# Attention in a graph and mixture-of-experts network: ScalarE copies transposed probabilities first, then normalizes rows

## The edit

On ScalarE, in each turn of this stage, the two copies of transposed probabilities are put ahead of the normalization of the rows. Operations, waits and buffers are the same.

```diff
                     def turn(s, parity):
-                        if has(s, -1) or has(s, 2):
-                            normalize(s - 1, 1 - parity)
                         if has(s, 0):
                             for half in range(2):
                                 act.wait_ge(probsT_ps.sem, probsT_ps.at(s, half + 1))
                                 a.activation(probsT[:, 4 * half:4 * half + 4], ps[:, HEADS + half], ACT.Copy).then_inc(probsT_sb.sem, 1)
+                        if has(s, -1) or has(s, 2):
+                            normalize(s - 1, 1 - parity)
                         here = [n for n, ahead in enumerate((-1, 2)) if has(s, ahead)]
```

## The computation

```python
q, k, v = (split_heads(h @ W.T + b) for W, b in ((Wq, bq), (Wk, bk), (Wv, bv)))   # 8 heads of 32
scores = jnp.where(adj == 0, -inf, einsum('bhqd,bhkd->bhqk', q, k) * scale)
out = einsum('bhqk,bhkd->bhqd', softmax(scores), v) @ Wo.T + bo
...
x = x + _L1_gnn_ref(_layernorm(x), adj, ...)      # this attention, 64 graphs of 128 rows
x = x + _L1_ffn_ref(_layernorm(x), ...)           # router: top 2 of 32 experts, then the experts
```

## Where the time went without the edit

| | |
|---|---|
| median of three runs | 4621.52 us (4612.35 to 4639.29) |
| the profiled execution's own time | 4604.68 us |
| its span | 4602.9 us |
| busy: PE, DVE, ACT, POOL | 78%, 59%, 36%, 39% |
| normalizing x3n on ScalarE | first 3547.9 us, last 4174.9 us |

### Its profile

The page is one execution under the profiler, slowest core; times in us unless marked ns, Lnnn a source line. Parts: engine busy times, 40 slices in busy tenths (PEclk is TensorE's granted clock), DMA queues, the critical chain, the costliest instruction groups (busy, mean ns, idle before and its releaser), DMA issues. The chain is left out here.

```text
span 4602.9 us, 187025 instructions
## 1 busy us (share of the span) xinstructions
PE 3579.2 (78%) x74352; PEld 2599.9 (56%) x74353; DVE 2723.8 (59%) x8453; ACT 1666.3 (36%) x4580; POOL 1809.9 (39%) x2149
## 2 busy tenths in 40 slices
PE   6888888888888884388888888888885888886940
PEld 4666555555566553256655656555553666665830
DVE  5655555566665553767676676766332666664633
ACT  2444343344444441123332223322222767662210
POOL 2333222222333222745454454544112555551036
PEclk8888888888888887599999999989887999998975
DMA  2333333333333334255655556455443111113544
GB/s 81 106 108 112 120 122 110 112 111 108 106 106 111 119 121 136 77 162 163 186 146 175 165 158 189 146 151 147 144 136 73 54 52 55 50 51 104 190 155 148
DMA packets 686611, 559.87 MB, mean 122 GB/s; under 512 B 231680, under 2 KB 587136, under 8 KB 686464
## 3 DMA queue, kind: packets, MB, share of 16 engines
q1 hardware_dynamic: 674176, 524.76, 37.5%
q0 software_dynamic: 12288, 33.57, 2.1%
HBM read 295.47 MB, written 262.67 MB: 121 GB/s over the span
## 5 line engine op out<-in xcount | busy, mean ns | idle before, releaser
L534 PE MATMUL a_ps<-a_wqkvg,a_x1nT 128*128 128x512 f32 x1024 | 544.6, 694 | 0.0
L694 POOL TENSOR_TENSOR a_rnorm<-a_ss,minus_half 128x16 f32<-128x16 f32 x64 | 185.6, 2900 | 647.3 <-DVE a_ss L859 647.3
L1489 ACT ACTIVATE c_uu<-c_ps 128x128 f32<-128x128 f32 x512 | 141.3, 276 | 801.4 <-PE c_ps L1268 801.4
L534 PEld LDWEIGHTS a_ps<-a_wqkvg,a_x1nT 128*128 128x128 f32 x1024 | 225.6, 227 | 269.1 <-issue 269.1
L1570 POOL TENSOR_TENSOR c_decay<-c_far,c_to_end 128x384 f32<-128x384 f32 (+2 forms) x192 | 149.5, 804 | 456.0 <-DVE c_q_mix L1673 397.4
L1251 PE MATMUL c_ps<-c_uu,c_k_mix 32*32 32x64 f32 x12288 | 266.2, 238 | 63.5 <-ACT c_uu L1489 45.6
L687 POOL TENSOR_TENSOR a_rstd<-a_var,minus_half 128x2 f32<-128x2 f32 x64 | 44.5, 695 | 588.7 <-DVE a_var L744 588.7
L635 ACT ACTIVATE a_tanh<-a_ps 128x512 f32<-128x512 f32 x256 | 152.1, 594 | 316.3 <-PE a_ps L534 316.3
L1251 PEld LDWEIGHTS c_ps<-c_uu,c_k_mix 32*32 32x32 f32 x12288 | 175.2, 113 | 135.3 <-issue 135.2
L577 PE MATMUL a_ps<-a_pT,a_qk 128*128 128x256 f32 x1024 | 237.5, 385 | 0.0
L1061 DVE TENSOR_TENSOR b_x_sys<-b_x_sys,b_prod_d 128x93 f32<-128x93 f32 (+15 forms) x248 | 225.3, 909 | 3.4
(11 more groups left out here) (361 smaller groups left out, 9435.6 us busy)
## 6 DMA issues: line engine op xcount, KB each, us to landing
scratch_kqT<-a_kqT SPq DMA_DIRECT2D x128, 512.0 KB
c_kqT<-scratch_kqT SPq DMA_DIRECT2D x128, 512.0 KB, 4.1
scratch_vs<-a_vs SPq DMA_DIRECT2D x64, 512.0 KB
c_vs<-scratch_vs SPq DMA_DIRECT2D x128, 256.0 KB, 4.3
c_far<-scratch_reach SPq DMA_DIRECT2D x256, 96.0 KB, 2.2
e_tile_x<-scratch_sorted_x SPq DMA_DIRECT2D x160, 128.0 KB, 2.1
scratch_sorted_y<-e_tile_y SPq DMA_DIRECT2D x40, 512.0 KB, 3.0
scratch_gate<-a_gate SPq DMA_DIRECT2D x64, 256.0 KB
```

What stands on the lines that cost most here:

```text
L534: last = mm(ps[:, u, bank], x1nT[:, u, k], wqkvg[:, n, k], start=k == 0, stop=k == 1)
L694: chain.done(g.tensor_tensor(rnorm[:, u], ss[:, u], c["minus_half"][:, 0:2 * H], ALU.pow))
L1489: a.activation(uu[:, t, block_cols(k)].rearrange("p (g d) -> p g d", d=DK), solved[:, k], ACT.Copy).then_inc(uu_ready.sem, 1)
```

## Measured

New time over old: 1.0167, so slower.

The changed kernel takes 4701.27 us, median of 4 runs (4695.27 to 4703.93); the kernel before takes 4620.27 us (4612.35 to 4639.29). The ratio is 1.0167, with a 95% interval of 1.0134 to 1.0200. That is 81 us slower: the forecast direction, 23 us more than the 4678 us predicted and 1.3 us above the stated range.

What follows compares the result with a forecast made beforehand. The prediction took the attention stage's turn as bound by one loop through several engines, none busy throughout; bothT 0.9 us later in 63 turns adds 57 us to 4602.9 us, with 4678 us predicted, range 4655 to 4700.

Steps and rivals of the forecast that it cites:

- the loop: Attention stage: one loop through several engines, none busy throughout, in turns of about 9.5 us; bothT 0.9 us later each turn.
- ScalarE's wait for the shift: ScalarE, attention stage: the 2.67 us wait hides none of the copies, so the normalization starts 0.99 us later.
- TensorE's transposes of the normalized rows: Attention stage, ahead of bothT: they run while ScalarE has nothing to do, 0.75 us with the gaps.
- the turn is late by as much: Attention stage: any lateness of ScalarE's copy into bothT delays the whole turn equally, 0.9 us.
- Weighing the values: TensorE, attention stage: it comes behind the rows' transposes and gains nothing.
- The term for the order: Attention stage: bothT 0.9 us later in each of 63 turns, 57 us in all.
- The way to the other side: Probabilities transposed 1 us ahead of the shift: both copies fit ScalarE's wait, about 4615 us; within 0.5% had 0.10.

## Review

### Why the prediction was right about the direction and too low by a third

**The main cause: in every turn ScalarE's copy of the transposed rows (bothT) comes 0.9 us later, and the turn is 0.8 us longer. That is 50 us of the 83.** Both kernels were run with useless transposes put into TensorE's wait for the normalized rows, four per turn in the old order and fourteen in the new one, so that none of the middle 54 turns had half clock. The stage then took 608.5 us in the old order and 658.6 us in the new one: 50.1 us, with 9.73 and 10.53 us per turn. By the medians of the whole kernel (4593.76 and 4652.41 us) it is 58.7 us; an estimate from the intervals of the two ratios gives this difference some 15 us either way, so 50 is not told from 59. The prediction had argued it from the loop: shift, normalization, rows' transposes, bothT, sig_e, routing, next shift. It forecast 0.9 us per turn and 57 us. The turn is longer by 0.80 and not 0.86 to 0.90 us because 0.05 us of the delay comes back between bothT and ScalarE's routing step sig_e.

**The two parts of that delay were as forecast.** ScalarE's wait for the shift was to hide none of the copies. In the changed trace the copies start 0.23 us behind the shift, and the normalization 1.20 us behind it; before it was 0.18. And TensorE's transposes of the normalized rows were to run with nothing to do on ScalarE meanwhile. ScalarE's copy into bothT, from the views of groups over 500 us of the stage, of the kernel before and of the changed one (busy time and mean ns of one, then idle time ahead of it):

```profile
L2158 ACT ACTIVATE d_bothT<-d_ps 128x512 f32<-128x512 f32 x50 | 29.7, 595 | 0.0
```

```profile
L2158 ACT ACTIVATE d_bothT<-d_ps 128x512 f32<-128x512 f32 x44 | 26.3, 597 | 35.0 <-PE d_ps L2046 35.0
```

That is 35.0 / 44 = 0.80 us per turn. It is a new wait in place of a copy that had run there. The Trainium skill, PSUM — Partial Sum Buffer, "Engine vs sequencer instructions", states that ScalarE's queue is strictly first in, first out; the trace agrees: the normalization had its shift at 3992.09 and started behind the copies at 3993.29, and the exponentials, whose maxima VectorE had ready at 3992.99, stayed behind bothT until 3995.62 while ScalarE stood idle.

With one of the two copies put back behind the normalization, the turn at full clock was 9.98 us and the kernel took 4630.3 us. So 0.55 us of the 0.80 came back with half of the change undone. The normalization comes 0.40 us sooner behind the shift than with both copies ahead (0.73 and 0.80 us in turns at full clock, for 1.13 and 1.19), and ScalarE's wait ahead of bothT is 0.27 us, as the copy behind the normalization covers most of the transposes. Another 0.15 us is from sig_e to the next shift (5.92 and 5.98 us, for 6.00 and 6.19), which was not traced to a cause: here bothT was later than in the old order by some 0.46 us and the turn by 0.25, so the prediction's "the turn is late by as much" holds only roughly.

**Weighing the values gained nothing, as forecast.** In the changed kernel it starts behind the rows' transposes (at 3995.01, where they start at 3994.43), though the probabilities had been copied since 3993.40.

**What failed: the sum took the order alone.** It was 0.9 us times 63 turns, and it put the cost of TensorE's clock at nothing. The term for the order was about right (50.1 us in the stage for 57), and the missing one was 33 us: of the middle 54 turns, 20 instead of 11 have a stretch at half clock (1.2 GHz), and each costs 2.3 us instead of 1.3 in the mean (what these 54 turns took above 54 turns at full clock, 45.1 and 14.1 us, by the number of stretches). In a turn of the costlier kind, 2.4 us above a turn at full clock, the projections of queries and keys behind bothT took 3.07 us instead of 1.95. The size follows from the stages with and without the filling transposes: 707.4 - 658.6 = 48.8 us of half clock in the new order, 624.6 - 608.5 = 16.1 us in the old, 32.7 us more. With the order's 50.1 that makes the 82.8 us measured in the stage. (The prediction's turns of about 9.5 us are one of two kinds that alternate, 9.46 and 10.00 us; its sum does not use them.)

**Why a stretch at half clock costs more in the new order.** The copies wait for TensorE's transposes of the probabilities, which stand behind its scores. With the copies ahead of the normalization, late scores hold up the normalization too, which the prediction did not price. At the end of a turn with such a stretch, first in the kernel before:

```profile
4024.03 0.20 POOL L2207 TENSOR_TENSOR d_shift<-d_mv,d_rstd 128x2 f32<-128x2 f32 x1
4024.40 0.60 ACT L2144 ACTIVATE d_xn<-d_x,d_shift,d_rstd 128x256 f32<-128x256 f32 x1 [0.55 <-POOL d_shift L2207]
...
4025.10 1.09 PE L2037 MATMUL d_ps<-ident,d_probs 128*128 128x128 f32 x8
```

and in the changed one:

```profile
4013.63 0.20 POOL L2207 TENSOR_TENSOR d_shift<-d_mv,d_rstd 128x2 f32<-128x2 f32 x1
...
4015.19 1.09 PE L2037 MATMUL d_ps<-ident,d_probs 128*128 128x128 f32 x8
...
4015.89 1.09 ACT L2151 ACTIVATE d_probsT<-d_ps 128x512 f32<-128x512 f32 x2 [1.95 <-PE d_ps L2037]
4016.86 0.60 ACT L2144 ACTIVATE d_xn<-d_x,d_shift,d_rstd 128x256 f32<-128x256 f32 x1
```

The old order normalizes 0.17 us behind the shift, before the late transposes. They then hold up the copies: bothT comes 2.36 us behind the normalization instead of 1.95, and the turn that begins there takes 11.25 us. The new order normalizes 3.03 us behind it, where 1.13 to 1.20 us are usual at full clock. With ten useless transposes in the wait, the normalization that ends a turn of 12.12 us (at 3755.32) comes 2.85 us behind the shift and the turn's other steps are unchanged, so there this path is the whole cost of the stretch, some 1.6 us.

**Why the new order has more half clock is settled only in part.** In the changed kernel TensorE waits 1.71 us for the normalized rows (before: 0.78), and one fall looked at came right behind such a wait (the wait ended at 4005.03, the clock fell at 4005.21). But in the kernel before a fall came 2.70 us into the work behind a pause (pause until 4015.68, granted clock 1.00 up to 4018.38 and 0.50 from there to 4021.79). With the wait filled wholly there was no half clock in the middle 54 turns. The Trainium skill, TensorE: Matmul & The Clock Gate, section "A second HAM failure mode: psum-queue depth-cycling", tells of a kernel in which "the PE micro-idles between MM groups frequently enough that HAM oscillates" between the two levels (PE is TensorE, HAM the block that gates its clock). The trace agrees in so far as the clock swings between 1.2 and 2.4 GHz here with no wait for normalized rows longer than 1.71 us. But the length of this wait does not set their number: with it shortened by four transposes to 1.27 us 9 turns had half clock, by ten to 0.62 us 8, and with it left at 1.71 us and the values written to another bank 7 (each counted in one execution). How the pauses of the turn combine into a fall was not found.

**The way to the other side** was that both copies might fit into ScalarE's wait for the shift. They do not: the transposes of the probabilities stand behind the scores on TensorE. In the changed kernel the scores end at 3991.70 (3990.97 + 0.73), 0.39 us ahead of the shift (3991.90 + 0.19 = 3992.09), and the transposes behind them take until 3992.72; they no longer wait for the addition to the values, as in the kernel before. A kernel that took that addition out of the way of the first half left the turn at 10.46 us. The condition itself was never produced, so its price is open.

### What to carry to other kernels

Where one engine serves two chains, look at what runs on it while the other engine works on the chain that closes the loop. A copy that seems to delay the loop may be what fills the gap, and put ahead of it, it is paid for while the gap stays open: here the normalization came 1.02 us later, and ScalarE then idled 0.75 us in each turn. The copy also brings its own wait into the loop: when TensorE ran at half clock, the normalization came 3.03 us behind the shift, in the turn looked at, where the old order had 0.17. Ahead of a wait, work comes free only if its inputs are there before the wait ends; read that from the trace, and again after the change, since the order of releases moves with it. In a stage where TensorE waits in every turn, count the turns with half clock before and after, and add that term to the sum and to the range.

### What the hardware showed that was not expected

- Useless work made the kernel before faster: four 128x128 transposes per turn, put into a wait of TensorE, took it from 4616.30 to 4593.76 us (ratio 0.9952, 0.9932 to 0.9972), and in the middle 54 turns of its trace the granted clock stayed at 2.4 GHz.
- The same idle of TensorE, 1.71 us in each turn, was followed by half clock in some turns and not in others, and a change that left that idle alone (values in another bank) brought 20 such turns of 54 down to 7.
- A fall to half clock need not come at once behind a pause of TensorE: one came 0.18 us into the new work (4005.21), another 2.70 us into it (4018.38). In the changed kernel a turn with a stretch of 3.4 us (mean clock 0.86) took some 1.6 us more, and one with a stretch of 6.8 us (mean clock 0.74) 2.4 us more than a turn at full clock. In the old order a stretch of 3.4 us cost 1.3 us.
